# A graph-attention kernel on one core: edge rows turned two slots ahead in two PSUM banks, five node pairs in a slot, 24 finished rows on chip

## The chip, the core and the metric

The kernel runs on one core of a Trainium2 chip. The core has a matrix engine (TensorE, PE in the profile, with its weight loads shown as PEld), VectorE (DVE), ScalarE (ACT), GpSimd (POOL) and the queue engine SyncE (SP). They work side by side and wait for each other through semaphores. The metric is the device time of one execution in microseconds.

## The reference

For 50000 nodes with 256 features and 25000 edges sorted by their target `dst`, the reference computes

```python
q, k, v = x@Wq+bq, x@Wk+bk, x@Wv+bv           # each as 8 heads of 32
e = edge_attr @ We
alpha = sum(q[dst] * (k[src] + e)) / sqrt(32)  # per edge and head
alpha = softmax of alpha over the edges of one dst
out = segment_sum((v[src] + e) * alpha, dst) + (x @ Ws + bs)
result = layernorm(x + out)                    # per node, 256 features
```

## The kernel before, in words

The work has two kinds. **Node work**: the 50000 nodes (padded) are 98 groups of 4 x 128 nodes. A *node pair* is half a group: TensorE multiplies two blocks of 128 nodes by the centred `I + Ws` (8 f32 matmuls, L1145) into bank 6 or 7, VectorE adds the bias (L833), ScalarE squares, VectorE makes the variance (L841), GpSimd its power -0.5 (L540), VectorE scales (L847), and SP stores the finished group. This is the result of every node that has no edge. **Edge work**: the edges are 196 tiles of 128. For a tile, GpSimd gathers the rows of its sources and targets with two indirect DMAs (`gather`, L549) into one of four buffers of `rows_in`. TensorE turns them by four transposes (`turn`, L1157) into PSUM bank 0, ScalarE copies them to `sd` as the high part (`high`, L653), and VectorE subtracts to get the low part (`low`, L868). TensorE then makes keys and values (`project_kv`), queries (`project_q`, L1165). VectorE and ScalarE form scores, group maxima and sums for four tiles at a time, and eight slots after its products a tile is summed by `aggregate` (L1165, L1176, L1177). `take_z` (L990), `square_z` (L694), and once in four tiles `variance_of` (L998), `root` on GpSimd (L569) and `offsets` (L1004) normalise it; `normalise` (L704) writes 128 finished rows into `zout`, a ring of `RZ` = 36 places, and `scatter` (L577) sends them with an indirect DMA to the nodes, over what the node work stored there. So the scatters begin only when every node group is stored, from slot 48 on, five in four slots until they have caught up with the finished rows (from slot 175 on, one a slot).

The order on each engine is written out by hand, as *slots* s from -2 to 215, one edge tile entering in each. TensorE's slot s is: `turn(s+1)`, pair 0, `aggregate(s-8)`, pair 1, `project_kv(s)`, pair 2, `project_q(s)`, once in four slots each `turn_alpha` and `turn_weights`, pair 3. After 14 pairs in a front part, four pairs go into every slot, so that the 196 pairs end in slot 43; after it a slot has edge work alone.

VectorE's slot s begins with `take_q(s-1)` (L979). In slots s = 1 mod 4 it goes on with a scan, `values`, a scan and then `variance_of` (L998); later in the slot come `low(s+1)`, in odd slots `low_e` (L875), then `take_z(s-8)`, `low_mv` (L972).

GpSimd's slot s is, in this order: `root(g)` in slots s = 1 mod 4 (it waits for `variance_of` of the same slot), `rstd` of a node pair, `gather(s+4)`, the scatters that are due, and the other node pairs. `gather(t)` also waits until `turn(t-4)` is done, since it writes over the buffer of that tile.

While there are node pairs, GpSimd also gathers rows for later (`gather_ahead(s)` in slot s, 42 tiles: 50, 53, ... 173) into memory, and SP reloads them into `rows_in` in the slot where `gather` would have been (`load_rows`, L475). So two of three tiles between 50 and 173 are gathered in line, and all after 173.

PSUM: bank 0 for the turned rows; 1 and 2 keys and values; 3 (from tile 60 on 3 and 7) queries; 4 (from 60 on 4 and 6) sums; 5 the small ones; 6 and 7 node pairs. `turn(t)` waits until `low(t-1)` has read bank 0.

At slot 147 VectorE does `mark_entries` (L1021 to L1036), preparation for the end of the kernel, in one piece.

Of the kernel before, what the change touches and what calls it, by code (L numbers as in the profile page):

```python
# [7 lines left out]
P = 128  # L8
D = 256
KC = D // P  # L10
# [6 lines left out]
EG = 4  # L17
# [3 lines left out]
TILES = EDGE_GROUPS * EG  # L21
# [17 lines left out]
RQ, RK = 1, 2  # L39
RD = 10  # L40
RSAME = 10
RV = 8
RMV = 3
RZ = 36
LAG = 8
FLAG_STEPS = 7
FRONT = 14
PER_SLOT = 4
SIGNALS = 12
SCATTER_FROM = 48  # L50
LATE = 11
SLOTS_FIRST = 7
FLAGS_FROM = 8
MARKS_FROM = 40
BOTH = 60
AHEAD, AHEAD_FROM, AHEAD_STEP = 42, 50, 3

# [27 lines left out]
def build(nc, xt, xrows, et, slots, dst_row, flag_rows, cols, edge_ends, entry_cols, entry_row,  # L85
# [4 lines left out]
    with ExitStack() as ctx:  # L90
# [39 lines left out]
        staged = rows_in[:, RIN:]  # L130
        sd = [sb(f"sd{i}", [P, 2 + RD, D], F32R) for i in range(2)]
        kv = sb("kv", [P, RK, 2 * H, HC])
# [31 lines left out]
        flat = area[:].rearrange("p n d -> p (n d)")  # L164
        late = flat[:, (RV + RMV + 2 * EG + LATE) * D:]
        target_row = late[0:EG * H, 0:EDGE_GROUPS * P].bitcast(I32)
        target = target_row.rearrange("p (g e) -> p g e", e=P)
        bias_kvq = flat[:, 0:3 * D]
        early = flat[:, (RV + RMV + 2 * EG) * D:]
        marks = early[:, 0:7 * TILES].rearrange("p (n t) -> p n t", t=TILES)  # L170
        assert 7 * TILES <= LATE * D
        col_i, end_i, inner = marks[:, 0:2].bitcast(I32), marks[:, 2:4].bitcast(I32), marks[:, 4:7]
# [102 lines left out]

        turn_b, kv_b, small_b = bank[0], bank[1:3], bank[5]
        aT_ps = small_b[0:EG * H, 0:P]
# [11 lines left out]
        def entry_bank(b):  # L289
            return (bank[0], bank[1], bank[2], bank[3])[b][0:EW, 0:D]  # L290

        def z_bank(t):
            return bank[4 + t % 2 * 2 if t >= BOTH else 4][:, 0:D]

        def q_bank(t):
            return bank[3 + t % 2 * 4 if t >= BOTH else 3][:, 0:Q]

# [40 lines left out]
        def extra(p):  # L338
            if p >= FRONT:
                n, m = 1 + (p - FRONT - FLAGS_FROM) // 4, (p - FRONT - MARKS_FROM) // 2  # L340
                if p % 4 == 0 and 1 <= n < FLAG_STEPS:
# [7 lines left out]

        assert (MARKS_FROM + 6) / PER_SLOT < LAG + 7  # L350
        assert FLAGS_FROM == 2 * PER_SLOT and FLAG_STEPS < LAG + 7 + LATE

# [174 lines left out]
        def _(pool):  # L527
# [54 lines left out]
            def edge_slot(s):  # L582
                if s == -2:
                    pool.wait_ge(prepared, 1)
                    for t in range(RIN - 2):
                        gather(t)
                g = group_at(s, LAG + EG + 1)
                if g is not None:
                    root(g)
                p = pair_at(s - 1, 3)  # L590
                if p is not None:
                    node_pair(p)
                gather(s + RIN)
# [24 lines left out]
        def _(act):  # L618
# [27 lines left out]
            def high(t):  # L646
                if not is_tile(t):
                    return
                act.wait_ge(turned, t + 1)
                over(act, kv_mm, t - 1)  # L650
                over(act, z_mm, t - RD + 1)
                src, dst = t % 2, 2 + t % RD
                nc.scalar.copy(sd[0][:, src:dst + 1:dst - src, :],  # L653
                               turn_b[:].rearrange("p (i d) -> p i d", i=2)).then_inc(high_ready, 1)

# [52 lines left out]
            def edge_slot(s):  # L708
                high(s + 1)
                g = group_at(s, 5)  # L710
                if g is not None:
                    weigh(g)
                for at_slot, k in ((s - 1, 3), (s, 0)):
                    p = pair_at(at_slot, k)
                    if p is not None:
                        node_pair(p)
# [21 lines left out]
        def _(dve):  # L738
# [123 lines left out]
            def low(t):  # L862
                if not is_tile(t):
                    return
                dve.wait_ge(high_ready, t + 1)
                src, dst = t % 2, 2 + t % RD
                hi, lo = (a[:, src:dst + 1:dst - src, :] for a in sd)
                nc.vector.tensor_tensor(lo, turn_b[:].rearrange("p (i d) -> p i d", i=2), hi.bitcast(F32),  # L868
                                        ALU.subtract).then_inc(low_ready, 1)
# [105 lines left out]
            def take_q(t):  # L975
                if is_tile(t):
                    dve.wait_ge(q_mm, t + 1)
                    over(dve, prod_ready, t - RQ + 1)
                    nc.vector.tensor_tensor(q[:, t % RQ, :], q_bank(t), bias_q[:], ALU.add).then_inc(q_copied, 1)  # L979

# [77 lines left out]
            def edge_slot(s):  # L1058
# [22 lines left out]
                if den_g is not None:  # L1081
                    share_out(den_g)
                messages(s - 7)
                scores(s - 1)
                low(s + 1)
                if pair_at(s, 0) is not None:
# [47 lines left out]
        def _(pe):  # L1134
# [15 lines left out]
            def turn(t):  # L1150
                if not is_tile(t):
                    return
                pe.wait_ge((gathered if ahead_of(t) is None else reloaded)[t % RIN], arrivals(t) * 32)
                over(pe, low_ready, t)
                for i in range(2):
                    for c in range(KC):
                        ins = nc.tensor.transpose(turn_b[:, (i * KC + c) * P:(i * KC + c + 1) * P],  # L1157
                                                  rows_in[:, t % RIN, i, c * P:(c + 1) * P], ident[:])
                ins.then_inc(turned, 1)
# [9 lines left out]
            def aggregate(t):  # L1169
                if not is_tile(t):  # L1170
                    return
                over(pe, z_copied, t - 1 if t > BOTH else t)
                product(z_bank(t), [a[:, 2 + t % RD, :] for a in sd], w_s, True, False)
                pe.wait_ge(same_ready, t + 1)
# [5 lines left out]
            def project_kv(t):  # L1180
# [3 lines left out]
                over(pe, kv_copied, t - 1)  # L1184
                product(kv_b[t % 2][:], [a[:, t % 2, :] for a in sd], w_kv, True, False)
                pe.wait_ge(e_low, t // 2 + 1)
# [3 lines left out]
            def project_q(t):  # L1190
                if not is_tile(t):
                    return
                over(pe, q_copied, t - 1 if t > BOTH else t)
                product(q_bank(t), [a[:, 2 + t % RD, :] for a in sd], w_q, True, True).then_inc(q_mm, 1)

# [12 lines left out]
            def edge_slot(s):  # L1208
# [3 lines left out]

                turn(s + 1)
                pair(0)
# [87 lines left out]
```

## Time and profile before

| | |
|---|---|
| median of 3 runs | 1255.53 us (1254.89 to 1256.41) |
| the profiled execution, its own time | 1255.81 us |
| span in that profile, first to last instruction | 1254.0 us |
| TensorE busy | 1207.1 us, 96% |
| VectorE busy | 1072.2 us, 85% |
| GpSimd busy | 857.3 us, 68% |
| ScalarE busy | 739.1 us, 59% |

Busy time of TensorE is from the start of the first to the modelled end of the last of overlapping matmuls, so "busy" is not its peak rate. GpSimd's busy time leaves out about 0.3 us that it spends between two DMA instructions (shown as idle, released by "issue"). Lines of the kernel are written L549 and so on.

### The profile page before, as it was taken

How to read it: one execution, taken by the hardware profiler on the slowest of the kernel's cores; microseconds unless marked ns; L12 is line 12 of the kernel's file. 1: busy time of each engine (PE TensorE's matmuls, PEld its weight loads, DVE VectorE, ACT ScalarE, POOL GpSimd, SP SyncE). 2: the span in 40 equal slices, each digit the busy share in tenths (PEclk: the TensorE clock that was granted, in tenths of full speed). 3: DMA queues.
4: the chain of work that ended last, by engine and by line, in shares of the span. 5: the costliest groups of instructions: out<-in, count | busy, mean ns of one | idle time of the engine just before them, and what ended most of it. 6: DMA issues, size and time to landing. Idle time of an engine off the chain costs nothing. (4 is left out here: it accounts for less than half of the span.)

```text
span 1254.0 us, 26980 instructions
## 1 busy us (share of the span) xinstructions
PE 1207.1 (96%) x7635; PEld 1096.9 (87%) x7635; DVE 1072.2 (85%) x3333; ACT 739.1 (59%) x2165; POOL 857.3 (68%) x748
## 2 busy tenths in 40 slices
PE   7799999999999999999999999999999999999983
PEld 6588888888888988889999999999999899999872
DVE  4789888787878878799999999999999999999983
ACT  2544455556555555566666666666666566666661
POOL 1556756566556656656877878778787677878865
PEclk9899999999999999999999999999999999999996
DMA  6799888888888888853444445455445444434311
GB/s 200 274 294 327 304 282 285 277 267 276 277 272 284 269 278 264 285 169 104 120 117 140 123 125 136 128 149 142 124 142 141 136 116 154 146 127 137 113 62 45
DMA packets 113803, 238.61 MB, mean 190 GB/s; under 512 B 31669, under 2 KB 46201, under 8 KB 113656
## 3 DMA queue, kind: packets, MB, share of 16 engines
q1 hardware_dynamic: 85240, 167.55, 40.6%
q0 software_dynamic: 28416, 69.35, 19.1%
q8 instruction: 63, 1.03, 0.4%
q14 instruction: 84, 0.69, 0.2%
HBM read 156.07 MB, written 88.80 MB: 195 GB/s over the span
## 5 line engine op out<-in xcount | busy, mean ns | idle before, releaser
L549 POOL DMA_INDIRECT rows_in<-xrows_dram,slot x308 | 372.7, 1210 | 85.4 <-issue 82.1
L1145 PE MATMUL bank<-w_y,xT 128*128 128x256 f32 x1568 | 372.0, 383 | 16.9 <-DVEq L760 9.0
L1145 PEld LDWEIGHTS bank<-w_y,xT 128*128 128x128 f32 x1568 | 288.0, 192 | 51.6 <-DVEq L760 9.0
L1165 PE MATMUL bank<-w_kv,sd 128*128 128x512 f32 x1176 | 311.1, 400 | 0.0
L577 POOL DMA_INDIRECT out_dram<-area,where x196 | 218.1, 1113 | 60.5 <-issue 56.0
L643 ACT ACTIVATE square<-y 128x256 f32<-128x256 f32 x392 | 159.7, 409 | 169.1 <-DVE var L841 107.5
L1165 PEld LDWEIGHTS bank<-w_kv,sd 128*128 128x128 f32 x1176 | 211.4, 189 | 35.6
L653 ACT CAST sd<-bank 128x512 fp32r<-128x512 f32 x196 | 115.0, 587 | 160.2 <-PE bank L1157 158.6
L1165 PE MATMUL bank<-w_s,sd 128*128 128x256 f32 x1176 | 191.0, 298 | 0.4 <-DVE area L990 0.4
L833 DVE TENSOR_TENSOR y<-bank,bias_s 128x512 f32<-128x512 f32 x196 | 134.1, 684 | 63.9 <-PE bank L1145 63.7
L540 POOL TENSOR_TENSOR rstd<-var,half 128x4 f32<-128x4 f32 x98 | 115.6, 1180 | 102.6 <-DVE var L841 100.3
L1165 PE MATMUL bank<-w_q,sd 128*128 128x264 f32 x1176 | 183.0, 291 | 0.0
L1165 PEld LDWEIGHTS bank<-w_e,e_part 128*128 128x128 f32 x1176 | 166.7, 189 | 15.9
L1165 PE MATMUL bank<-w_e,e_part 128*128 128x256 f32 x1176 | 170.4, 281 | 0.0
L1165 PEld LDWEIGHTS bank<-w_q,sd 128*128 128x128 f32 x1176 | 158.5, 189 | 2.2
L1165 PEld LDWEIGHTS bank<-w_s,sd 128*128 128x128 f32 x1176 | 155.3, 190 | 2.6 <-DVE area L990 0.7
L668 ACT COPY kv<-bank 128x512 f32<-128x512 f32 x196 | 114.2, 583 | 61.0 <-PE bank L1165 57.6
L562 POOL DMA_INDIRECT rows_in<-xrows_dram,slot x84 | 85.6, 1018 | 83.4 <-DMA ahead<-rows_in 62.3
L868 DVE TENSOR_TENSOR sd<-bank,sd 128x512 fp32r<-128x512 f32 x196 | 132.1, 674 | 0.0
L1157 PE MATMUL bank<-ident,rows_in 128*128 128x128 f32 x784 | 119.9, 276 | 2.5 <-DMA rows_in<-xrows_dram,slot 1.3
L979 DVE TENSOR_TENSOR q<-bank,bias_q 128x264 f32<-128x264 f32 x196 | 83.0, 424 | 41.0 <-PE bank L1165 40.6
L704 ACT ACTIVATE area<-area,offset,rstd 128x256 f32<-128x256 f32 x196 | 116.8, 598 | 1.8 <-DVE offset L1004 1.8
(119 smaller groups left out, 1727.5 us busy)
## 6 DMA issues: line engine op xcount, KB each, us to landing
xT<-xt_dram SPq DMA_DIRECT2D x98, 512.0 KB, 4.5
out_dram<-y SPq DMA_DIRECT2D x98, 512.0 KB, 3.9
eT<-et_dram SPq DMA_DIRECT2D x98, 256.0 KB
dst_all<-dst_row_dram SPq DMA_DIRECT2D x49, 256.0 KB
ahead<-rows_in SPq DMA_DIRECT2D x42, 256.0 KB, 4.8
rows_in<-ahead SPq DMA_DIRECT2D x84, 128.0 KB, 2.6
rows_in<-xrows_dram,slot POOLq DMA_INDIRECT x392, 4.0
out_dram<-area,where POOLq DMA_INDIRECT x196
```

Source lines behind the costliest of these rows:

```text
L540: nc.gpsimd.tensor_tensor(rstd[u % 3][:], var[u % 2][:], half[:], ALU.pow).then_inc(rstd_ready, 1)
L549: nc.gpsimd.indirect_dma_start(out=rows_in[:, t % RIN, i, :], out_offset=None, in_=xrows, in_offset=bass.IndirectOffsetOnAxis(ap=slot[:, t ...
L577: nc.gpsimd.indirect_dma_start(out=out, out_offset=bass.IndirectOffsetOnAxis(ap=where[:, t:t + 1], axis=0), in_=zout[:, t % RZ, :], in_off ...
L643: nc.scalar.activation(square[j % 2][:], y[:, u % RY, j, :], ACT.Square, accum_out=ssq[u % 2][:, j:j + 1]).then_inc(squared, 1)
L653: nc.scalar.copy(sd[0][:, src:dst + 1:dst - src, :], turn_b[:].rearrange("p (i d) -> p i d", i=2)).then_inc(high_ready, 1)
L668: nc.scalar.copy(kv[:, t % RK, :, 0:C], kv_b[t % 2][:].rearrange("p (h c) -> p h c", c=C)).then_inc(kv_copied, 1)
L704: nc.scalar.activation(zout[:, t % RZ, :], z_sb[:, t % (2 * EG), :], ACT.Identity, bias=offset[g % 2][:, j:j + 1], scale=rstd2[g % 2][:, j ...
L833: nc.vector.tensor_tensor(y[:, u % RY, 2 * b:2 * b + 2, :], node_bank(p)[:].rearrange("p (j d) -> p j d", j=2), bias_s[:].unsqueeze(1).to_ ...
L868: nc.vector.tensor_tensor(lo, turn_b[:].rearrange("p (i d) -> p i d", i=2), hi.bitcast(F32), ALU.subtract).then_inc(low_ready, 1)
L1145: ins = nc.tensor.matmul(node_bank(p)[:, i * D:(i + 1) * D], xT[:, u % RX, c, 2 * b + i, :], w_y[:, c, :], start=(c == 0), stop=(c == KC - 1))
L1157: ins = nc.tensor.transpose(turn_b[:, (i * KC + c) * P:(i * KC + c + 1) * P], rows_in[:, t % RIN, i, c * P:(c + 1) * P], ident[:])
L1165: ins = nc.tensor.matmul(to, rows[a][:, c * P:(c + 1) * P], weights[b][:, c, :], start=(first and n == 0), stop=(last and n == len(terms) ...
```

## The change

1. `LEAD_FROM = 44`: up to slot 43 `turn(s+1)` stands in slot s as before; in slot 44 both `turn(45)` and `turn(46)`; from slot 45 on `turn(s+2)`. `high` and `low` move with it. Two banks are used in turn for tiles over 44 (0 and 6), and `turn(t)` waits for `low(t-2)` instead of `low(t-1)`. `sd` has three places for the rows that are used soon (RS = 3) and 11 for those used late. `gather(s+4)` and `load_rows(s+4)` stay where they are in GpSimd's and SP's slot s, and `rows_in` still has four buffers.
2. The queries have bank 3 alone, also after tile 60; the sums have banks 4 and 7.
3. Five node pairs in a slot, so that the 196 pairs end in slot 34. The fifth stands at the end of TensorE's slot; ScalarE and GpSimd do it at the start of the next, VectorE after `share_out` of the next.
4. 36 tiles instead of 42 are gathered ahead (50, 53, ... 155), as there are fewer slots with node pairs.
5. The scatters begin in slot 38 instead of 48, five in four slots; they have caught up in slot 125 instead of 175.
6. `zout` has 24 places instead of 36; `normalise(t)` waits for the scatter of tile t-24. The flags of segment starts, loaded early, lie in the memory of `z_sb` and `zout` (`late`, `marks`).

```diff
-RD = 10
+RS, RD = 3, 11
-RZ = 36
+RZ = 24
-PER_SLOT = 4
+PER_SLOT = 5
-SCATTER_FROM = 48
-LATE = 11
+SCATTER_FROM = 38
-FLAGS_FROM = 8
-MARKS_FROM = 40
+FLAGS_FROM = 10
+MARKS_FROM = 50
-AHEAD, AHEAD_FROM, AHEAD_STEP = 42, 50, 3
+LEAD_FROM = 44
+AHEAD, AHEAD_FROM, AHEAD_STEP = 36, 50, 3
...
-        late = flat[:, (RV + RMV + 2 * EG + LATE) * D:]
+        late = flat[:, (RV + RMV) * D:]
-        early = flat[:, (RV + RMV + 2 * EG) * D:]
-        marks = early[:, 0:7 * TILES].rearrange("p (n t) -> p n t", t=TILES)
+        marks = late[:, EDGE_GROUPS * P:EDGE_GROUPS * P + 7 * TILES].rearrange("p (n t) -> p n t", t=TILES)
...
+        def turn_bank(t):
+            return bank[6 if t > LEAD_FROM and t % 2 else 0]
+
         def z_bank(t):
-            return bank[4 + t % 2 * 2 if t >= BOTH else 4][:, 0:D]
-        def q_bank(t):
-            return bank[3 + t % 2 * 4 if t >= BOTH else 3][:, 0:Q]
+            return bank[4 + t % 2 * 3 if t >= BOTH else 4][:, 0:D]
+        q_b = bank[3][:, 0:Q]
+
+        def turned_in(s):
+            return [s + 1] if s < LEAD_FROM else [s + 1, s + 2] if s == LEAD_FROM else [s + 2]
...
     GpSimd, edge_slot
-                p = pair_at(s - 1, 3)
-                if p is not None:
-                    node_pair(p)
+                for k in (3, 4):
+                    if pair_at(s - 1, k) is not None:
+                        node_pair(pair_at(s - 1, k))
                 gather(s + RIN)
...
     ScalarE, high and edge_slot
-                over(act, kv_mm, t - 1)
+                over(act, kv_mm, t - RS + 1)
...
-                high(s + 1)
+                for t in turned_in(s):
+                    high(t)
-                for at_slot, k in ((s - 1, 3), (s, 0)):
+                for at_slot, k in ((s - 1, 3), (s - 1, 4), (s, 0)):
...
     VectorE, edge_slot
                 if den_g is not None:
                     share_out(den_g)
+                if pair_at(s - 1, 4) is not None:
+                    node_pair(pair_at(s - 1, 4))
                 messages(s - 7)
                 scores(s - 1)
-                low(s + 1)
+                for t in turned_in(s):
+                    low(t)
...
     TensorE, turn, project_q and edge_slot
-                over(pe, low_ready, t)
+                if t == LEAD_FROM + 1:
+                    pe.wait_ge(biased, 2 * NODE_GROUPS)
+                over(pe, low_ready, t - 1 if t > LEAD_FROM + 1 else t)
...
-                over(pe, q_copied, t - 1 if t > BOTH else t)
-                product(q_bank(t), [a[:, 2 + t % RD, :] for a in sd], w_q, True, True).then_inc(q_mm, 1)
+                over(pe, q_copied, t)
+                product(q_b, [a[:, RS + t % RD, :] for a in sd], w_q, True, True).then_inc(q_mm, 1)
...
-                turn(s + 1)
+                for t in turned_in(s):
+                    turn(t)
                 pair(0)
                 aggregate(s - LAG)
...
                 pair(3)
+                pair(4)
```

## Rows read from the trace of the kernel before

**Rows 1.** The page: busy time and count, granted clock of TensorE in 40 slices.
```profile
PE 1207.1 (96%) x7635; PEld 1096.9 (87%) x7635; DVE 1072.2 (85%) x3333; ACT 739.1 (59%) x2165; POOL 857.3 (68%) x748
PEclk9899999999999999999999999999999999999996
```
**Rows 2.** The transposes of L1157 (four a tile) in three stretches: us, PE and PEld busy.
```profile
101.84:525.04 423.20, 22.80 (x152) 19.04 (x152) 1.00 0.84 282
610.99:783.55 172.56, 24.56 (x160) 18.26 (x160) 1.00 0.46 126
1098.73:1184.90 86.17, 12.28 (x80) 9.12 (x80) 1.00 0.41 130
```
**Rows 3.** TensorE in order of time (start, us): slots 65, 67, 69 begin.
```profile
636.81 0.60 PE L1157 MATMUL bank<-ident,rows_in 128*128 128x128 f32 x4
...
645.53 0.66 PE L1157 MATMUL bank<-ident,rows_in 128*128 128x128 f32 x4
...
654.07 0.60 PE L1157 MATMUL bank<-ident,rows_in 128*128 128x128 f32 x4
```
**Rows 4.** TensorE in order of time where it waited: slots 46 and 148.
```profile
553.96 0.63 PE L1157 MATMUL bank<-ident,rows_in 128*128 128x128 f32 x4 [0.67 <-DVE sd L868]
555.00 0.98 PE L1165 MATMUL bank<-w_s,sd 128*128 128x256 f32 x6 [0.42 <-DVE area L990]
...
1001.48 0.28 PE L1199 MATMUL bank<-ident,alpha 128*32 128x128 f32 x1 [2.30 <-DVE alpha L900]
...
1003.65 2.76 PE L1165 MATMUL bank<-w_kv,sd 128*128 128x512 f32 x6
```
**Rows 5.** VectorE in order of time, slot 65.
```profile
636.90 0.43 DVE L979 TENSOR_TENSOR q<-bank,bias_q 128x264 f32<-128x264 f32 x1 [0.94 <-PE bank L1165]
...
638.22 0.13 DVE L998 TENSOR_SCALAR vare<-z_ssq 128x4 f32<-128x4 f32 x1
...
640.28 0.67 DVE L875 TENSOR_TENSOR e_part<-eT,e_part 128x512 fp32r<-128x512 f32 x1
...
641.23 0.41 DVE L972 TENSOR_TENSOR mv_part<-area,mv_part 128x256 fp32r<-128x256 f32 x1
```
**Rows 6.** GpSimd in order of time: slot 65, then slot 69.
```profile
638.44 1.29 POOL L569 TENSOR_TENSOR rstd<-vare,half 128x4 f32<-128x4 f32 x1 [1.63 <-DVE vare L998]
639.94 2.22 POOL L549 DMA_INDIRECT rows_in<-xrows_dram,slot  x1 [0.20 <-issue]
642.46 1.67 POOL L549 DMA_INDIRECT rows_in<-xrows_dram,slot  x1 [0.30 <-issue]
...
658.32 1.08 POOL L549 DMA_INDIRECT rows_in<-xrows_dram,slot  x1 [0.19 <-issue]
659.70 1.68 POOL L549 DMA_INDIRECT rows_in<-xrows_dram,slot  x1 [0.30 <-issue]
```
**Rows 7.** GpSimd's second gathers of tiles 193 and 195, and TensorE's turns that waited.
```profile
1187.48 0.96 POOL L549 DMA_INDIRECT rows_in<-xrows_dram,slot  x1 [0.30 <-issue]
1190.25 0.65 PE L1157 MATMUL bank<-ident,rows_in 128*128 128x128 f32 x4 [0.21 <-DMA rows_in<-xrows_dram,slot]
1195.28 1.00 POOL L549 DMA_INDIRECT rows_in<-xrows_dram,slot  x1 [0.30 <-issue]
1198.90 0.42 PEld L1157 LDWEIGHTS bank<-ident,rows_in 128*128 128x128 f32 x4 [0.18 <-DMA rows_in<-xrows_dram,slot]
```
**Rows 8.** The gathers of L549 from tile 175's first to just before tile 195's: us, POOL busy.
```profile
1100.30:1193.95 93.65, 44.93 (x40) 1.00 0.40 126
```
**Rows 9.** The page: DMA issues, KB each, median us from issue to landing.
```profile
rows_in<-ahead SPq DMA_DIRECT2D x84, 128.0 KB, 2.6
rows_in<-xrows_dram,slot POOLq DMA_INDIRECT x392, 4.0
```
**Rows 10.** The page: groups of instructions, busy us, mean ns, idle before and its releasers.
```profile
L549 POOL DMA_INDIRECT rows_in<-xrows_dram,slot x308 | 372.7, 1210 | 85.4 <-issue 82.1 <-PE bank L1157 2.4 <-ACT area L704 0.6
L577 POOL DMA_INDIRECT out_dram<-area,where x196 | 218.1, 1113 | 60.5 <-issue 56.0
```

More of the change, by code:

```diff
@@ L130, in build @@
         staged = rows_in[:, RIN:]
-        sd = [sb(f"sd{i}", [P, 2 + RD, D], F32R) for i in range(2)]
+        sd = [sb(f"sd{i}", [P, RS + RD, D], F32R) for i in range(2)]
         kv = sb("kv", [P, RK, 2 * H, HC])
@@ L168, in build @@
         bias_kvq = flat[:, 0:3 * D]
-        early = flat[:, (RV + RMV + 2 * EG) * D:]
-        marks = early[:, 0:7 * TILES].rearrange("p (n t) -> p n t", t=TILES)
-        assert 7 * TILES <= LATE * D
+        marks = late[:, EDGE_GROUPS * P:EDGE_GROUPS * P + 7 * TILES].rearrange("p (n t) -> p n t", t=TILES)
+        assert EDGE_GROUPS * P + 7 * TILES <= (2 * EG + RZ) * D
         col_i, end_i, inner = marks[:, 0:2].bitcast(I32), marks[:, 2:4].bitcast(I32), marks[:, 4:7]
@@ L274, in build @@
         t_out = sem("t_out")
-        turn_b, kv_b, small_b = bank[0], bank[1:3], bank[5]
+        kv_b, small_b = bank[1:3], bank[5]
         aT_ps = small_b[0:EG * H, 0:P]
@@ L339, in extra @@
             if p >= FRONT:
-                n, m = 1 + (p - FRONT - FLAGS_FROM) // 4, (p - FRONT - MARKS_FROM) // 2
-                if p % 4 == 0 and 1 <= n < FLAG_STEPS:
+                n, m = 1 + (p - FRONT - FLAGS_FROM) // PER_SLOT, (p - FRONT - MARKS_FROM) // 2
+                if (p - FRONT) % PER_SLOT == 0 and 1 <= n < FLAG_STEPS:
                     return [("flags", n)]
@@ L350, in build @@
         assert (MARKS_FROM + 6) / PER_SLOT < LAG + 7
-        assert FLAGS_FROM == 2 * PER_SLOT and FLAG_STEPS < LAG + 7 + LATE
+        assert FLAGS_FROM == 2 * PER_SLOT and FLAG_STEPS < LAG
         block = ctx.enter_context(nc.Block())
@@ L649, in high @@
                 act.wait_ge(turned, t + 1)
-                over(act, kv_mm, t - 1)
+                over(act, kv_mm, t - RS + 1)
                 over(act, z_mm, t - RD + 1)
-                src, dst = t % 2, 2 + t % RD
+                src, dst = t % RS, RS + t % RD
                 nc.scalar.copy(sd[0][:, src:dst + 1:dst - src, :],
-                               turn_b[:].rearrange("p (i d) -> p i d", i=2)).then_inc(high_ready, 1)
+                               turn_bank(t)[:].rearrange("p (i d) -> p i d", i=2)).then_inc(high_ready, 1)
             def high_e(m):
@@ L865, in low @@
                 dve.wait_ge(high_ready, t + 1)
-                src, dst = t % 2, 2 + t % RD
+                src, dst = t % RS, RS + t % RD
                 hi, lo = (a[:, src:dst + 1:dst - src, :] for a in sd)
-                nc.vector.tensor_tensor(lo, turn_b[:].rearrange("p (i d) -> p i d", i=2), hi.bitcast(F32),
+                nc.vector.tensor_tensor(lo, turn_bank(t)[:].rearrange("p (i d) -> p i d", i=2), hi.bitcast(F32),
                                         ALU.subtract).then_inc(low_ready, 1)
@@ L978, in take_q @@
                     over(dve, prod_ready, t - RQ + 1)
-                    nc.vector.tensor_tensor(q[:, t % RQ, :], q_bank(t), bias_q[:], ALU.add).then_inc(q_copied, 1)
+                    nc.vector.tensor_tensor(q[:, t % RQ, :], q_b, bias_q[:], ALU.add).then_inc(q_copied, 1)
             def take_z(t):
@@ L1153, in turn @@
                 pe.wait_ge((gathered if ahead_of(t) is None else reloaded)[t % RIN], arrivals(t) * 32)
-                over(pe, low_ready, t)
+                if t == LEAD_FROM + 1:
+                    pe.wait_ge(biased, 2 * NODE_GROUPS)
+                over(pe, low_ready, t - 1 if t > LEAD_FROM + 1 else t)
                 for i in range(2):
                     for c in range(KC):
-                        ins = nc.tensor.transpose(turn_b[:, (i * KC + c) * P:(i * KC + c + 1) * P],
+                        ins = nc.tensor.transpose(turn_bank(t)[:, (i * KC + c) * P:(i * KC + c + 1) * P],
                                                   rows_in[:, t % RIN, i, c * P:(c + 1) * P], ident[:])
@@ L1172, in aggregate @@
                 over(pe, z_copied, t - 1 if t > BOTH else t)
-                product(z_bank(t), [a[:, 2 + t % RD, :] for a in sd], w_s, True, False)
+                product(z_bank(t), [a[:, RS + t % RD, :] for a in sd], w_s, True, False)
                 pe.wait_ge(same_ready, t + 1)
@@ L1184, in project_kv @@
                 over(pe, kv_copied, t - 1)
-                product(kv_b[t % 2][:], [a[:, t % 2, :] for a in sd], w_kv, True, False)
+                product(kv_b[t % 2][:], [a[:, t % RS, :] for a in sd], w_kv, True, False)
                 pe.wait_ge(e_low, t // 2 + 1)
```

## The prediction

> **What bounds the kernel now.** I read the page's first two parts, then the transposes of TensorE in stretches, which count the slots, then TensorE, VectorE and GpSimd in order of time within one slot, and last GpSimd's gathers at the end. TensorE is busy for 96% of the span, and its granted clock is full in nearly every slice [rows 1]. Busy time alone could hide waits, so I look for the length of a slot. In the stretch from 611.0 to 783.6 us there are 160 transposes, 40 tiles: 172.56 / 40 = 4.31 us a slot of pure edge work. In the stretch with four pairs a slot there are 38 tiles: 423.2 / 38 = 11.14 us, so a pair costs (11.14 - 4.31) / 4 = 1.71 us [rows 2]. Within the edge stretch TensorE's matmuls follow each other without a wait, so 4.31 us is TensorE's own work, and the total of this work is not changed by how many pairs go into a slot: five a slot give 12.9 us and end nine slots sooner. The kernel is bound by TensorE. What can be won is only its waits. After the start I find these large ones: 0.67 and 0.42 us at the hand-over from node to edge work (VectorE is behind with `low` and `take_z`), 2.30 us before the turn of the scores in slot 148 (VectorE is held by `mark_entries`), with a half clock after it, in which a block of keys and values takes 2.76 us [rows 4], and about 1 us in all in the last ten tiles, where the gathered rows have not landed [rows 7]. What can be lost is more: an engine off the path that has less room than it seems. GpSimd, 68% busy [rows 1], is that engine.
>
> **The change part by part.**
>
> *The lead of two slots (1), on TensorE's side.* The wait of `turn` for `low`, and that of `project_kv` for `low`, get a slot more of room. In the stretch of 40 slots nothing of the kind is waited for [rows 2, 3], so this gains nothing there. At the hand-over it gives nothing, since the lead begins only at slot 44. In slot 148 the wait is for the scores of VectorE, which the lead does not touch: 0. That queries have one bank (2) makes `project_q` wait there for `take_q`, but in the same stall, since the scores stand behind `take_q` on VectorE: 0.
>
> *The lead, on GpSimd's side.* Here is the cost. `gather(t)` stays in GpSimd's slot t-4, but the rows are now turned in slot t-2 instead of t-1: 2 x 4.31 = 8.63 us after the slot's start instead of 12.94. Take t = 69, slot 65, which TensorE begins at 636.81 [rows 3]. VectorE takes the queries at 636.90 and makes `vare` at 638.22 [rows 5]; GpSimd waited 1.63 us for it, makes the root at 638.44, and then the two gathers, which end at 644.13, 7.3 us after the slot's start [rows 6]. From the end of the second gather to the turn that waited for it, two rows show 1190.25 - 1188.44 = 1.8 us and 1198.90 - 1196.28 = 2.6 us [rows 7]; the page's median of 4.0 us from issue, with 1.0 for the instruction itself, would be 3.0 [rows 9]. So these rows land 9.1 to 9.9 us (10.3 by the page's median) after the slot's start; needed then: 8.6. In slot 69 the root was not waited for, and the gathers end at 661.38, also 7.3 us after 654.07 [rows 3, 6]. The late tiles are t = 1 mod 4 gathered in line, since only their slot begins with a root tied to VectorE: of 57, 61, ... 153 these are 17. That is 0.5 to 1.3 us each, up to 1.7 by the page; I take 1.15, near the upper row, as other tiles are late at times as well: 17 x 1.15 = 19.5 us, bounds 0 and 29. A wait does not repay itself: VectorE's `vare` is tied to TensorE's slot, so the next such slot starts the same chain. `turn` is first in TensorE's slot and everything behind it (`aggregate`, `project_kv`, `project_q`) waits with it. That the buffer of `rows_in` comes free a slot sooner gives nothing back: GpSimd waited for that only 2.4 us in the whole run [rows 10]. The reloaded tiles, 2.6 us to landing [rows 9], are issued by SP and stay in time: 0.
>
> The gathers of that slot are long: 2.22 and 1.67 us, where others take 0.96 to 1.00 [rows 6, 7]. They lie beside VectorE's L875 at 640.28 and L972 at 641.23 [rows 5], which read two operands from the on-chip memory. The Trainium skill (GPSIMD Engine Reference, section 1, Specifications) says that GpSimd shares its interfaces to this memory with VectorE and is in contention with instructions that have two inputs there; the trace agrees with 2.22 against 1.00 us. By this rule the stretching stays, since the change leaves those two instructions where they are in the slot. Were it gone, the pair would take 2 x (1.0 + 0.3) = 2.6 instead of 4.2 us, land by 8.3 us at most, and this term would be 0.
>
> *36 tiles ahead instead of 42 (4).* From tile 156 on all 40 tiles are gathered in line, before only the last 22. The trace shows what such a stretch costs GpSimd: from the first gather of tile 175 to that of tile 195 it takes 93.65 us for 20 tiles, 4.68 us each [rows 8], with one scatter a slot, while TensorE made 20 slots in 86.17 us, 4.31 each [rows 2]. It lived on the slack of a three-slot lead and had used it up at the end [rows 7]. Now the lead is a slot (4.31 us) less, and this is more than what is left, so TensorE goes at GpSimd's pace: 40 x (4.68 - 4.31) = 14.8 us, less the 1 us already lost before: 13.8. Bounds: 5 (only what is over a slack of 8.6 us) and 18 (both gathers now and then stretched).
>
> *Scatters from slot 38, hand-over, 24 rows (5, 6).* In slots 38 to 45 all tiles are gathered in line and five scatters fall on four slots, which did not come together before. By the rows of gathers (44.93 / 40 = 1.12 and 0.3 for issue [rows 8]) and scatters (1.11 and 0.3 [rows 10]) GpSimd needs 2 x 1.42 + 1.25 x 1.41 + 1.5 / 4 = 5.0 us a slot against 4.31: 8 slots give 5.5 us of backlog, and one gather ahead in slot 35 (2.6 us) adds to it. Then at slot 44 the lead shrinks. Against the slack of the 3-slot lead I count 3 us of waits; bounds 0 and 6. `normalise(24)` to `(27)` wait for scatters issued only one slot before; ScalarE is 59% busy [rows 1] and absorbs most: within the same bounds. Later the ring is never full.
>
> *Five pairs a slot (3).* VectorE, ScalarE and GpSimd have 5/4 of the node work in 12.9 / 11.1 of the time, and the slots stay TensorE's: 0. At the start one more pair lies before the first turn, which waited a little for its rows: -0.5 (bounds -1 and +1). The flags' new place (6) moves no instruction: 0.
>
> **Sum.** -0.5 + 19.5 + 13.8 + 3 = 35.8 us on the profiled execution's 1255.8: 1291.6. It stands 0.3 us above the median of the runs, so I say 1291. The own range of this case is 1276 to 1304.
>
> **The rivals.**
> - *The gathers come in time in the middle.* If GpSimd, freed by the earlier `turned` and the new places of the scatters, meets VectorE's long reads less, the 17 waits vanish and the end stretch and hand-over remain: 1255.5 + 13.8 + 3 = 1272, down to 1264 with the lower bounds. For it: a pair without stretching takes 2.6 us. Against: both slots that I looked at end at 7.3 us although they began 1.1 us apart.
> - *The clock falls with the waits.* After the 2.30 us wait the keys took 2.76 instead of some 1.5 us, 1.2 lost [rows 4]. If each of the 17 waits did this: 17 x 1.2 = 20 more, 1311. Against: the waits of 0.67 and 0.42 us at the hand-over were followed by full clock [rows 1], and mine are nearer to those.
> - *Faster.* GpSimd's place is set by the freed buffer after all, the rows land a slot sooner with it, and the lead then covers VectorE's lateness at the hand-over and the late rows of the end: 1255.5 - 0.67 - 0.42 - 1 - 0.5 - 1 (part of the stall of slot 148) = 1251 to 1252. It decides if the gathers of t = 1 mod 4 end less than 6 us after their slot's start. Against it stands the 1.63 us wait for `vare`, which no buffer shortens.
> - *The change does nothing measurable*: TensorE's work alone sets the time and GpSimd keeps up just so: 1255.
>
> **How the numbers follow.** Chances: forecast 0.66 (1291), gathers in time in the middle 0.14 (1272), clock 0.09 (1311), faster 0.06 (1251), nothing 0.05 (1255). The range reaches from 1264 to 1312: it holds the forecast and the two neighbours in most of their width, and leaves the last two out. Faster by over 0.2% 0.06, within 0.2% (2.5 us, about what a measurement of this kernel can tell) 0.05, slower 0.89.
>
> **What would show it right or wrong.** Right: between tiles 57 and 153 the turns of t = 1 mod 4 have idle time in front of them, ended by the DMA of `rows_in`, about 1 us each, and the slots in between are 4.31 us; 40 tiles from 156 on take 4.6 to 4.8 us each; the total of TensorE's waits for `rows_in` grows from under 4 us to over 30; the node stretch is 12.9 us a slot. Wrong: edge slots of 4.31 us throughout; or half clock in rows of the middle; or a wait for VectorE (`low`, queries) or for ScalarE at the head of the list; or GpSimd's root in slots 1 mod 4 coming before 1.4 us after the slot's start.

## The result

The changed kernel takes 1303.29 us (median of 8 runs, 1300.42 to 1307.13), the kernel before 1255.27 us on the same chips: a ratio of 1.0386, 95% interval 1.0371 to 1.0401. It is 3.9% slower; the prediction said slower, 1291 us with a range of 1264 to 1312. The profiled execution has a span of 1300.9 us, 46.9 more than before.

The page of the changed kernel: busy time, granted clock, and the row of the transposes (L1157 before is L1169 now), whose columns are those of [rows 10].
```profile
PE 1214.2 (93%) x7635; PEld 1098.0 (84%) x7635; DVE 1074.6 (83%) x3333; ACT 733.2 (56%) x2165; POOL 847.0 (65%) x748
PEclk9899999999999999999999999999999999999996
L1169 PE MATMUL bank<-ident,rows_in 128*128 128x128 f32 x784 | 121.0, 277 | 37.3 <-DMA rows_in<-xrows_dram,slot 35.2
```
Against [rows 1] the work is the same: as many matmuls (7635) and the same clock in every slice. TensorE is busy for 7.1 us more (1214.2 against 1207.1) and idle for 39.8 us more (1300.9 - 1214.2 = 86.7 against 46.9), so the loss is mostly waiting. What is new is the last row: TensorE sits idle for 37.3 us before transposes, and 35.2 of them are ended by the landing of gathered rows.

The transposes in three stretches, as in [rows 2]: 25 slots with five node pairs, then tiles 57 to 154, and the last 40 tiles.
```profile
113.17:433.77 320.60, 15.00 (x100) 12.52 (x100) 1.00 0.84 287
601.15:1056.97 455.82, 61.05 (x392) 44.01 (x393) 0.99 0.44 124
1056.97:1240.18 183.21, 24.79 (x160) 17.95 (x160) 1.00 0.41 124
```
The first has 100 / 4 = 25 slots, 320.6 / 25 = 12.82 us each: TensorE's own pace, as expected of five pairs at 1.71 us. The second has 98 tiles in 455.8 us, 4.65 us a slot; the kernel before took 427.2 us (4.36 a slot, the stall of slot 148 included) for the same 98 tiles. The third has 40 tiles at 4.58.

One late tile of the changed kernel, in order of time: VectorE and GpSimd in slot 65, then the starts of TensorE's slots 65, 66 and 67 (start, us, operation).
```profile
648.56 0.14 DVE L1005 TENSOR_SCALAR vare<-z_ssq 128x4 f32<-128x4 f32 x1
650.62 0.67 DVE L882 TENSOR_TENSOR e_part<-eT,e_part 128x512 fp32r<-128x512 f32 x1
651.56 0.41 DVE L979 TENSOR_TENSOR mv_part<-area,mv_part 128x256 fp32r<-128x256 f32 x1
```
```profile
648.78 1.29 POOL L575 TENSOR_TENSOR rstd<-vare,half 128x4 f32<-128x4 f32 x1 [1.61 <-DVE vare L1005]
650.27 2.21 POOL L555 DMA_INDIRECT rows_in<-xrows_dram,slot  x1 [0.20 <-issue]
652.78 1.67 POOL L555 DMA_INDIRECT rows_in<-xrows_dram,slot  x1 [0.30 <-issue]
```
```profile
647.27 0.66 PE L1169 MATMUL bank<-ident,rows_in 128*128 128x128 f32 x4
651.52 0.60 PE L1169 MATMUL bank<-ident,rows_in 128*128 128x128 f32 x4
657.72 0.66 PE L1169 MATMUL bank<-ident,rows_in 128*128 128x128 f32 x4 [1.60 <-DMA rows_in<-xrows_dram,slot]
...
659.60 2.66 PE L1177 MATMUL bank<-w_kv,sd 128*128 128x512 f32 x6
```
Measured from the slot's start at 647.27 (now the turn of tile 67), these are the rows that [rows 5, 6] show for the same slot before, to some 0.1 us. GpSimd waits for `vare` of that slot, makes the root, and its two gathers end at 654.45, 7.2 us after the start. They are tile 69's rows, now turned first thing in slot 67. The turn comes at 657.72, after 1.60 us of waiting, 3.3 us after the second gather's end. Of the 16 late tiles of this kind between 57 and 153, 15 have such a pair of gathers (2.2 and 1.7 us), which end 7.1 to 7.3 us after the slot's start, and 8.4 in the case of tile 153.

### The profile page after: what moved, and what is told of

Its sections match the earlier page's. It is cut to its first block and busy times, and to the rows that moved or that the text cites. A ratio compares the mean times of both kernels' runs of the same rounds, so it can differ in the third digit from the quotient of the medians.

```text
span 1300.9 us, 26970 instructions
## 1 busy us (share of the span) xinstructions
PE 1214.2 (93%) x7635; PEld 1098.0 (84%) x7635; DVE 1074.6 (83%) x3333; ACT 733.2 (56%) x2165; POOL 847.0 (65%) x748
## 3 DMA queue, kind: packets, MB, share of 16 engines
q8 instruction: 63, 1.03, 0.3%
## 5 line engine op out<-in xcount | busy, mean ns | idle before, releaser
L555 POOL DMA_INDIRECT rows_in<-xrows_dram,slot x320 | 375.7, 1174 | 89.1 <-issue 83.9
L1155 PE MATMUL bank<-w_y,xT 128*128 128x256 f32 x1568 | 366.0, 383 | 18.3 <-DVEq L767 8.9
L583 POOL DMA_INDIRECT out_dram<-area,where x196 | 227.2, 1159 | 64.2 <-issue 55.5
L1177 PEld LDWEIGHTS bank<-w_kv,sd 128*128 128x128 f32 x1176 | 211.4, 189 | 35.2
L546 POOL TENSOR_TENSOR rstd<-var,half 128x4 f32<-128x4 f32 x98 | 105.5, 1077 | 149.8 <-DVE var L848 148.7
L1169 PE MATMUL bank<-ident,rows_in 128*128 128x128 f32 x784 | 121.0, 277 | 37.3 <-DMA rows_in<-xrows_dram,slot 35.2
L1169 PEld LDWEIGHTS bank<-ident,rows_in 128*128 128x128 f32 x784 | 89.8, 141 | 49.1 <-DMA rows_in<-xrows_dram,slot 41.7
```

Source lines behind the costliest of these rows:

```text
L546: nc.gpsimd.tensor_tensor(rstd[u % 3][:], var[u % 2][:], half[:], ALU.pow).then_inc(rstd_ready, 1)
L555: nc.gpsimd.indirect_dma_start(out=rows_in[:, t % RIN, i, :], out_offset=None, in_=xrows, in_offset=bass.IndirectOffsetOnAxis(ap=slot[:, t ...
L583: nc.gpsimd.indirect_dma_start(out=out, out_offset=bass.IndirectOffsetOnAxis(ap=where[:, t:t + 1], axis=0), in_=zout[:, t % RZ, :], in_off ...
L1155: ins = nc.tensor.matmul(node_bank(p)[:, i * D:(i + 1) * D], xT[:, u % RX, c, 2 * b + i, :], w_y[:, c, :], start=(c == 0), stop=(c == KC - 1))
L1169: ins = nc.tensor.transpose(turn_bank(t)[:, (i * KC + c) * P:(i * KC + c + 1) * P], rows_in[:, t % RIN, i, c * P:(c + 1) * P], ident[:])
L1177: ins = nc.tensor.matmul(to, rows[a][:, c * P:(c + 1) * P], weights[b][:, c, :], start=(first and n == 0), stop=(last and n == len(terms) ...
```

## The experiments

For each run I compare where TensorE stands when it starts `project_kv` of a tile, since this is the same place of the program with and without the lead. The table gives, from the start times in the traces, how many us later than the kernel before (541.2, 595.2, 1022.4, 1204.5, end 1254.0). Single profiled executions differ by some 1 us in the start of the kernel (-1.1 to +1.6 in variants that don't touch it), so differences between columns say more than one cell. The profiled execution of e2 was the slower of two (1299.4 and 1293.4 us), and so was that of e6 (1286.1 and 1278.6), so their rows stand 3 to 4 us above their medians.

| run | median us | tile 43 | tile 55 | tile 153 | tile 195 | end |
|---|---|---|---|---|---|---|
| changed kernel | 1303.3 | 4.9 | 7.4 | 36.0 | 45.1 | 46.9 |
| e1, without the lead | 1266.7 | 4.0 | 3.5 | 1.9 | 8.0 | 9.4 |
| e7, e1 with 36 rows on chip | 1263.1 | 3.2 | 1.2 | 0.8 | 6.1 | 8.5 |
| e2, the lead on the kernel before | 1296.4 | 1.1 | 2.7 | 34.9 | 46.6 | 43.6 |
| e3, changed, gather ahead of root | 1270.7 | 3.3 | 3.1 | 6.6 | 11.8 | 13.1 |
| e4, changed, five buffers | 1265.6 | 4.7 | 4.2 | 2.6 | 7.5 | 9.3 |
| e6, changed, low_e early | 1282.3 | 5.5 | 5.3 | 23.3 | 28.1 | 30.3 |
| e8, before, one query bank | 1254.6 | 0.9 | 0.9 | -0.4 | -0.3 | -1.3 |
| e10, before, marks in steps | 1252.5 | -1.1 | -1.1 | -5.7 | -3.4 | -4.6 |
| e5, before, gather ahead of root | 1259.3 | 0.6 | 0.8 | -0.5 | 3.4 | 2.2 |
| e9, e10 and e5 together | 1252.7 | -0.2 | 0.0 | -4.7 | -2.0 | -3.2 |
| e11, e10 with 44 tiles ahead | 1251.3 | 1.6 | 1.9 | -2.7 | -2.6 | -2.9 |

**e1: the changed kernel without the lead.**
```diff
-LEAD_FROM = 44
+LEAD_FROM = 1000
```


> The changed kernel with LEAD_FROM = 1000: rows are turned one slot ahead to the end, all else as changed (five pairs a slot, 24 rows on chip, scatters from slot 38, 36 tiles ahead). Theory A, the lead took a slot (4.31 us) from the gathers: the waits of turn for rows_in between products 55 and 153 go (28.6 us more there than in the kernel before; at most 3 more now), the stretch 153 to 195 loses 4 to 9 us less its slack, front and hand-over stay at about +5: 1262 to 1268 us. Theory B, the moved load (five pairs, earlier scatters, fewer tiles ahead) makes the loss and not the lead: it stays within 5 us of the changed kernel, 1298 to 1305.

Measured: 1266.73 us, 1.0087 (1.0057 to 1.0116) of the kernel before. Transposes of e1, the stretch from 594 to 1027 us.
```profile
594.00:1027.00 433.00, 60.80 (x396) 45.15 (x397) 1.00 0.47 133
```
Between the products of tiles 55 and 153 there are 98 slots in 425.6 us, 4.34 each, 1.6 us less than in the kernel before, where the changed kernel loses 28.6. Of the 46.9 us, 37.5 go with one constant. Theory B falls for all but 9.4 us.

**e2: the lead alone, on the kernel before.**
```diff
-RD = 10
+RS, RD = 3, 11
-RZ = 36
+RZ = 32
-SIGNALS = 12
+SIGNALS = 8
-SCATTER_FROM = 48
-LATE = 11
+SCATTER_FROM = 46
+LATE = 7
+LEAD_FROM = 48
...
-                turn(s + 1)
+                for t in turned_in(s):
+                    turn(t)
```


> The kernel before with the lead alone (turn two slots ahead from slot 48, banks 0 and 6, sd with 3 and 11 places, queries in one bank): four pairs a slot and 42 tiles ahead as before. For the memory the ring of finished rows has 32 places instead of 36, with 8 signals, and the scatters begin in slot 46. Theory A: waits for rows_in of 1.2 to 2 us for each in-line tile t = 1 mod 4 from 57 on, some 25 us by product 153; the last 22 in-line tiles at GpSimd's pace, 22 x 0.37 = 8 us: 1284 to 1294. Theory B: within 5 us of the kernel before, 1250 to 1260.

Measured: 1296.41 us, 1.0319 (1.0257 to 1.0381), the median of two executions, 2.4 us over the upper expectation. The waits of e2 (who waited for whom: us in total, times, longest).
```profile
PE bank L1167 <- DMA rows_in<-xrows_dram,slot: 37.1, 32, 2.2
```
The lead costs the old kernel as much as the new one, with four pairs a slot, 42 tiles ahead and scatters from slot 46. So it is not the company of the other edits that makes it dear. The granted clock of this run fell to half (0.50) for 3.4 us in four places between tiles 66 and 151, against two in the changed kernel (shown below); that is part of what lies over the expectation.

**e3: the gather ahead of the root in GpSimd's slot.**
```diff
-                g = group_at(s, LAG + EG + 1)
-                if g is not None:
-                    root(g)
...
                 gather(s + RIN)
+                g = group_at(s, LAG + EG + 1)
+                if g is not None:
+                    root(g)
```


> The changed kernel, but GpSimd's slot does gather(s+4) ahead of root(g), so that this gather no longer stands behind the wait for vare. Theory A, with its chain as read (wait for vare, root, two gathers stretched beside VectorE's reads): the gathers of t = 1 mod 4 end 2.6 to 4 us after their slot's start instead of 7.3, the middle waits go, the end stretch stays at GpSimd's pace (4.6 to 4.7 us a slot) as far as it was: 1270 to 1280. Rival C, GpSimd's total load (about 97% of a slot in the middle) sets the pace and the order in its slot does not matter: 1298 to 1305. Rival D: the root coming 3 us later delays offsets and the finished rows, a new wait of ScalarE or VectorE: above 1305.

Measured: 1270.73 us, 1.0115 (1.0073 to 1.0157). GpSimd of e3, slot 65, which TensorE begins at 641.46.
```profile
641.79 0.98 POOL L555 DMA_INDIRECT rows_in<-xrows_dram,slot  x1 [0.31 <-issue]
643.08 1.26 POOL L555 DMA_INDIRECT rows_in<-xrows_dram,slot  x1 [0.30 <-issue]
644.35 1.14 POOL L575 TENSOR_TENSOR rstd<-vare,half 128x4 f32<-128x4 f32 x1
```
The gathers end at 644.34, 2.9 us after the start of the slot instead of 7.2, and the pair takes 2.6 us instead of 4.2. The lead is still two slots. The loss from tile 55 to 153 falls from 28.6 to 3.5 us. Rival C, GpSimd's total load as the pace of the middle, falls: the work is the same and only its order changed. Rival D is not seen here: VectorE's wait for the root in `offsets` is 1.2 us in all, as in the changed kernel.

**e4: five buffers, the lead of the gathers back at three slots.**
```diff
-RIN = 4
+RIN = 5
```


> The changed kernel with five buffers of rows_in instead of four, so that gather(s+5) and load_rows(s+5) stand in slot s: the lead of the gathers over the turn is three slots again. Theory A: as without the lead, the middle waits go (under 3 us), the last 40 tiles lose 40 x 0.37 = 15 us less some 7 us of slack: 1262 to 1270. Theory B and rival C (pace of GpSimd): 1295 to 1305.

Measured: 1265.63 us, 1.0074 (1.0045 to 1.0104). Transposes of e4, the same stretch as e1's.
```profile
594.00:1027.00 433.00, 60.80 (x397) 45.13 (x396) 1.00 0.47 133
```
These are e1's figures to 0.02 us. Turning two slots ahead costs nothing if the gathers move with it, and it also gains nothing: 1265.6 against 1266.7 without it.

**e6: VectorE's two-input read moved off the gathers.**
```diff
+                if s % 2:
+                    low_e((s + 1) // 2)
                 messages(s - 7)
...
                 compare(s)
-                if s % 2:
-                    low_e((s + 1) // 2)
```


> The changed kernel, but VectorE does low_e (two operands from the on-chip memory) before messages and not after compare: in slots 1 mod 4 some 1.7 us sooner, while GpSimd is at the root and not yet at the gathers. Theory S, the 2.2 us of the first gather comes from VectorE's two-input reads: it takes 1.0 to 1.4 us, the rows land about 1 us sooner, the waits of turn in the middle (24 us in 17 tiles) fall to 6 to 14: 1284 to 1294. Rival, these gathers are long for a reason of their own (the place in the slot, the DMA rings): within 3 us of the changed kernel, 1299 to 1305.

Measured: 1282.34 us, 1.0218 (1.0185 to 1.0250), 1.7 us below the range of theory S; the two executions, 1278.6 and 1286.1 us, lie 7.5 apart. GpSimd and VectorE of e6 in slot 65, which begins at 644.22.
```profile
645.86 1.95 POOL L575 TENSOR_TENSOR rstd<-vare,half 128x4 f32<-128x4 f32 x1 [3.07 <-DVE vare L1005]
648.01 1.03 POOL L555 DMA_INDIRECT rows_in<-xrows_dram,slot  x1 [0.20 <-issue]
649.34 0.96 POOL L555 DMA_INDIRECT rows_in<-xrows_dram,slot  x1 [0.30 <-issue]
```
```profile
646.24 0.67 DVE L882 TENSOR_TENSOR e_part<-eT,e_part 128x512 fp32r<-128x512 f32 x1
```
The first gather takes 1.03 us instead of 2.21, the second 0.96 instead of 1.67; the root, now beside `e_part`, takes 1.95 instead of 1.29. The stretching goes with VectorE's instruction to whatever GpSimd does at that time, as the rule cited in the prediction has it (the Trainium skill, GPSIMD Engine Reference, section 1, Specifications). All waits of tiles 1 mod 4 between 57 and 153 are gone. 18 us are left between tiles 55 and 153: 14.8 are waits for rows, all of tiles 2 mod 4, and the clock was half for 3.4 us in two places, after waits of 2.45 and 2.11 us. Two scatters follow the gathers in slots 1 mod 4, and the next gather stands behind them. They stood there in the changed kernel too, but there the wait for tile 69 had put TensorE back, and tile 70 was not waited for. Taking one wait away uncovers the next.

**e7: e1 with 36 rows on chip.**
```diff
-RS, RD = 3, 11
+RS, RD = 2, 10
-RZ = 24
+RZ = 36
-LEAD_FROM = 44
+LEAD_FROM = 1000
```


> As e1_no_lead (the changed kernel without the lead), with 36 finished rows on chip instead of 24. Theory R: ScalarE's waits for scatters at 529 to 545 us (7 us in three places) go, and with them some of the waits of TensorE for VectorE at the hand-over: 0.5 to 2 us less than e1_no_lead up to product 46, 1264.5 to 1266. Rival: those waits of ScalarE are hidden, as VectorE waits at the hand-over for its node work anyway: no difference over 0.3 us up to product 46.

Measured: 1263.12 us, 1.0065 (1.0046 to 1.0084). ScalarE's wait in e1, and TensorE's waits of e1 at the hand-over that e7 does not have.
```profile
ACT area L710 <- DMA out_dram<-area,where: 6.8, 3, 2.9
```
```profile
538.55 0.63 PE L1169 MATMUL bank<-ident,rows_in 128*128 128x128 f32 x4 [0.31 <-DVE sd L875]
539.59 0.97 PE L1177 MATMUL bank<-w_s,sd 128*128 128x256 f32 x6 [0.42 <-DVE area L997]
548.93 0.63 PE L1169 MATMUL bank<-ident,rows_in 128*128 128x128 f32 x4 [0.75 <-DVE sd L875]
549.98 0.97 PE L1177 MATMUL bank<-w_s,sd 128*128 128x256 f32 x6 [0.42 <-DVE area L997]
```
At tile 55 e7 is 1.2 us behind the kernel before, e1 3.5: 2.3 us go with the short ring, by way of ScalarE's three waits for scatters, which e7 does not have, and VectorE's lateness behind them; the four waits above are 1.9 of them. The size is less sure than the rows: profiled executions differ by about 1 us in the start, the intervals of e1 and e7 overlap, and e7 has two and ten places of `sd` instead of three and eleven. Theory R holds, a little over its size.

**e8: queries in one bank, on the kernel before.**
```diff
-            return bank[3 + t % 2 * 4 if t >= BOTH else 3][:, 0:Q]
+            return bank[3][:, 0:Q]
-                over(pe, q_copied, t - 1 if t > BOTH else t)
+                over(pe, q_copied, t)
```


> The kernel before, with the queries in bank 3 alone after tile 60 too (as in the change), nothing else. Theory Q: in slot 148 the one wait of 2.30 us for the scores splits into one before the queries and one before the turn of the scores, together about as long, and no half clock follows: 1.2 to 1.8 us faster, 1253.5 to 1254.5. Rival: the split does not matter, the half clock comes as before: within 0.5 us of the kernel before. Second rival: take_q is late in other slots too and a bank less costs 1 us or more.

Measured: 1254.56 us, 0.9991 (0.9982 to 1.0000). TensorE of e8 at slot 148, beside [rows 4].
```profile
1001.07 1.00 PE L1165 MATMUL bank<-w_q,sd 128*128 128x264 f32 x6 [1.68 <-DVE q L979]
1002.42 0.28 PE L1199 MATMUL bank<-ident,alpha 128*32 128x128 f32 x1 [0.35 <-DVE alpha L900]
1003.10 0.63 PE L1157 MATMUL bank<-ident,rows_in 128*128 128x128 f32 x4 [0.40 <-DVE sd L868]
1004.51 1.53 PE L1165 MATMUL bank<-w_kv,sd 128*128 128x512 f32 x6
```
The wait of 2.30 is split into 1.68 and 0.35, and the keys after it take 1.53 us instead of 2.76. In the profile this is worth 1.3 us, in the medians 0.5, with an interval that just touches none. It is not certain: e7 has the same split waits (1.32, 0.35, 0.40) and still had half clock behind them, while e1, with 1.33, 0.34 and 0.40 at this place, had full clock and keys of 1.53 us. TensorE of e7, clock from 1003.5 to 1006.8 us (seventh column).
```profile
1003.50:1006.80 3.30, 3.30 (x14) 3.01 (x13) 3.30 (x11) 1.93 (x7) 1.43 (x2) 0.50 0.00 0
```
So whether the half clock follows a split wait is not settled here.

**e10: `mark_entries` in 12 steps, on the kernel before.**
```diff
-                if s == MARKS:
-                    mark_entries()
+                if s % 2 == 0 and 0 <= s // 2 - 75 < 12:
+                    mark_entries(s // 2 - 75)
```


> The kernel before, with VectorE's mark_entries cut into 12 steps, one in each even slot from 150 to 172, instead of one block of 4.5 us in slot 147. Theory: the waits at slot 148 (2.30 and 0.40 us) and the half clock behind them (1.2 us) go, each step fits the room of an even slot: 3 to 4.3 us faster, 1251 to 1252.5. Rival: VectorE, 93% busy, has no such room, each step makes TensorE wait 0.1 to 0.4 us later: no gain, 1254 to 1258.

Measured: 1252.52 us, 0.9979 (0.9970 to 0.9988). Up to tile 153 it gains 4.6 us, and gives 2.3 back by tile 195. The waits for rows in e10; before they were 2.2 us by the weight loads.
```profile
PEld bank L1162 <- DMA rows_in<-xrows_dram,slot: 5.3, 6, 1.7
```
My reading is that TensorE's stall at slot 148 had given GpSimd time for the last stretch, in which it is the slower one; e11 tests this.

**e5: the gather ahead of the root, on the kernel before** (the edit of e3).

> The kernel before, but GpSimd's slot does gather(s+4) ahead of root(g). Here the lead is three slots and the rows are late only in the last ten tiles. Theory A: 0.5 to 1 us faster at most, since in the last stretch GpSimd's pace (4.68 us a slot) counts and not its order: 1254.5 to 1255.5. Rival: gathers no longer beside VectorE's two-input reads make the pace itself shorter (4.5 a slot): 1 to 1.5 us faster, waits for rows_in at 0. Other rival: the root 3 us later makes VectorE wait in offsets: 1256 to 1262.

Measured: 1259.26 us, 1.0035 (1.0023 to 1.0047): slower. VectorE of e5 in the last stretch.
```profile
1153.89 0.16 DVE L1004 SCALAR_TENSOR_TENSOR offset<-z_sum,rstd 128x4 f32<-128x4 f32 x1 [2.40 <-POOL rstd L569]
...
1190.34 0.16 DVE L1004 SCALAR_TENSOR_TENSOR offset<-z_sum,rstd 128x4 f32<-128x4 f32 x1 [2.39 <-POOL rstd L569]
```
Where GpSimd is late, the root is late with it, and VectorE, which has no room, waits in `offsets`. These waits are 9.4 us in all, against 2.3 before. Theory A was wrong here, the other rival right. The cure for the short lead is a cost where there is none.

**e9: both.**

> The kernel before with both: mark_entries in 12 steps and gather ahead of root. If the two are independent, the sum of their gains: 1250 to 1252. If the root's delay costs VectorE the room that the steps need: no better than the steps alone.

Measured: 1252.65 us, 0.9976 (0.9967 to 0.9986): no better than the steps alone (1252.52), so the order of GpSimd's slot adds nothing. VectorE waits for the root in `offsets` here too (8.0 us in all), and yet the 4 us that e5 lost are not seen; no run shows why.

**e11: e10 with 44 tiles gathered ahead.**
```diff
-AHEAD, AHEAD_FROM, AHEAD_STEP = 42, 50, 3
+AHEAD, AHEAD_FROM, AHEAD_STEP = 44, 50, 3
```


> As e10_spread (the kernel before with mark_entries in 12 steps), with 44 tiles gathered ahead instead of 42, so that tiles 176 and 179 are reloaded by SP and GpSimd has four gathers less (some 5.7 us) in the last stretch. e10_spread wins 4.6 us at slot 148 and gives 2.3 back in the waits for rows_in of the last ten tiles. Theory: those waits go: 1.5 to 3 us faster than e10_spread, 1249.5 to 1251. Rival: the two more gathers ahead fall into the hand-over (slots 42 and 43) and cost as much there: 1252 to 1254.

Measured: 1251.29 us, 0.9969 (0.9958 to 0.9981). The waits for rows in e11.
```profile
PEld bank L1162 <- DMA rows_in<-xrows_dram,slot: 3.2, 5, 1.8
```
Between tiles 153 and 195 it now loses 0.1 us, where e10 gave back 2.3. It is the fastest version, 4 us below the kernel before and 52 below the changed one. Against e10 the gain is 1.2 us by the medians, and their intervals overlap: not a clear difference. But GpSimd, with four gathers less in the last stretch, hardly holds TensorE back there any more, as the reading of e10 has it.

## Why the prediction was right, point by point

*What bounds the kernel: right.* TensorE's work stayed as it was; 12.82 us a slot with five pairs, against 12.9 said, and the loss is idle time.

*The lead on GpSimd's side: right in its mechanism, too small in its size.* Said: 19.5 us (bounds 0 and 29) in tiles 57 to 153. Of the 17 tiles named, 16 waited, 23.2 us in all by the idle times before their turns, 1.45 each against 1.15. The term that was too small is the landing: I took it from turns at the end of the kernel (1.8 and 2.6 us after the second gather), while for these 16 the turn comes 2.5 to 3.9 us after it, 3.0 on average. This is what the page's median gave, 4.0 - 1.0 = 3.0, which I had as the upper end only. Tile 117 did not wait: its gathers took 1.03 and 1.34 us and ended 5.7 us after the slot's start.

The whole loss in these tiles is larger, 28.6 between the products of tiles 55 and 153 and 1.2 before them (the turn of tile 57 stands ahead of the product of tile 55): 29.8, just over the upper bound. 1.9 us of it are waits of five tiles 2 mod 4. And two of the waits were followed by half clock. TensorE's waits of tiles 121 and 153, then the stretches behind the waits of tiles 69 and 121, the clock in the seventh column.
```profile
897.08 0.74 PE L1169 MATMUL bank<-ident,rows_in 128*128 128x128 f32 x4 [1.98 <-DMA rows_in<-xrows_dram,slot]
1048.44 0.66 PE L1169 MATMUL bank<-ident,rows_in 128*128 128x128 f32 x4 [2.00 <-DMA rows_in<-xrows_dram,slot]
```
```profile
658.60:662.00 3.40, 3.40 (x13) 2.92 (x12) 2.17 (x6) 1.69 (x5) 2.70 (x3) 0.50 0.41 122
897.50:900.90 3.40, 3.40 (x15) 3.11 (x13) 2.17 (x6) 1.88 (x5) 2.71 (x3) 0.50 0.21 67
```
There the keys take 2.66 us (the row at 659.60 above). The two slots at each place are 3.2 and 3.6 us longer than before, of which 1.6 and 2.0 are the waits, so half clock cost 1.6 us each, 3.3 in all: the rival of the clock was true for 2 of the 16 waits. The length of the wait does not tell which: full clock followed the waits of 2.00 us (tile 153) and 2.02 us (tile 141). Against these stand 1.7 us that slot 148 no longer costs. Some 3 us are left, in steps of 0.1 to 0.2 us a slot, whose cause no run shows.

*The rival that the gathers come in time in the middle* was wrong for this kernel, but e3 and e6 show its reasoning: without the stretching (e6) the tiles 1 mod 4 are in time. The second half of what would make it true, the earlier free buffer, counts for nothing: GpSimd waited for a buffer for 3.7 us in the whole changed run and for 2.4 before. Its lower end was added wrongly: with both lower bounds it is 1255.5 + 5 + 0 = 1260.5, not 1264.

*The last 40 tiles: right in kind, too large.* Said 13.8 us; measured 45.1 - 36.0 = 9.1 from tile 153 to 195, and 1.8 more after it. TensorE does go at GpSimd's pace there: GpSimd waits only 2.5 us for the results of other engines in these 183 us. But the pace was 4.58 us a tile (183.21 / 40) and not 4.68. That is not because gathers are stretched less often: they take 1.14 us on average (88.85 / 78), against 1.12 before. The stretch of [rows 8] was not one with one scatter a slot: it has 22 scatters in 20 tiles, the changed one 40 in 40.
```profile
1100.30:1193.95 93.65, 24.95 (x22) 1.00 0.40 126
1056.97:1240.18 183.21, 44.23 (x40) 1.00 0.41 124
```
A tenth of a scatter a tile, at 1.4 us with its issue, is 0.14 us, enough for the difference of 0.10. What share of this term is the lead's is open. Without the lead, but with the rest of the change, the same tiles cost 5.3 us (e7: 6.1 - 0.8) or 6.1 (e1); with the lead and all 42 tiles gathered ahead they cost 11.7 (e2: 46.6 - 34.9). These do not add up to 9.1.

*The hand-over: too small.* Said 3 us, bounds 0 and 6. Measured: 7.4 at tile 55, some 1 of it the start and 1.2 the wait of tile 57, which belongs to the lead's term: 5.2. Of the 7.4, 3.9 go with the lead (7.4 against e1's 3.5), and 2.3 with the ring of 24 rows (e1 against e7). The step that failed is "ScalarE absorbs most": ScalarE waited 7 us for scatters and this came out in TensorE's waits for `low` and `take_z`.

*The start: -0.5 said*, the first turn no longer waits for its rows, but TensorE waits 1.62 us for `xT` at 58.6 us instead; the sum is not clear of the 1 us by which executions differ.

*The marks, one query bank: 0 said.* 1.7 us of gain (33.9 at tile 150 against 35.6 at tile 145), by waits that are split; e8 shows 0.5 to 1.3 us by itself, the cause (the clock) not settled.

The sum of 35.8 was 11 us short: 10 from the middle, 2 from the hand-over, 1 to 2 each from start and tail, less 5 from the last tiles. So it was partly luck that the total came nearer than its parts: the term for the last tiles was too large and hid part of what the middle lacked. Of the signs that were named, the waits of tiles 1 mod 4, the total of the waits (35.2 us) and the node stretch came as said. One sign of being wrong came too, half clock in rows of the middle, in two places; and the last 40 tiles, at 4.58 us, lay just under the 4.6 to 4.8 said.

## What to carry to other kernels

If a consumer moves a slot ahead, move its producer with it, or count what the lead still covers in the slot where the producer starts latest; an average of the slack hides that slot. The engine with 68% busy was the one without room: its chain inside one slot in four (a wait for another engine, a root, two gathers, the landing) was 10.4 us long and the lead went from 12.9 to 8.6. Fewer long stalls of the main engine also seem to take time away from the engines that catch up during them (e10), so look at the next-slowest engine after each gain; e6 shows the same inside one engine, where the next gather is late as soon as the first is not.

## What the runs showed of the hardware

A gather instruction on GpSimd took 1.0 us alone and 2.2 us beside a VectorE subtraction that reads two operands from the on-chip memory (`low_e`, 0.67 us); moved by 1.7 us, the same subtraction left the gather at 1.03 us, and GpSimd's power function beside it took 1.95 us instead of 1.29. To lie beside it is not enough; the place counts to a tenth of a microsecond. After 600 us of the changed kernel, 26 gathers have `low_e` begin 0.2 to 0.6 us after them. In 16 of them it begins 0.31 to 0.35 us after, and they take 1.9 to 2.2 us; the other ten, with it at 0.22 to 0.29 or at 0.38 to 0.57 us, take 1.0. Tile 117, which was in time, is one of the ten. GpSimd, then VectorE.
```profile
871.65 1.03 POOL L555 DMA_INDIRECT rows_in<-xrows_dram,slot  x1 [0.20 <-issue]
```
```profile
872.14 0.67 DVE L882 TENSOR_TENSOR e_part<-eT,e_part 128x512 fp32r<-128x512 f32 x1
```
The turns that waited came 2.5 to 3.9 us (mean 3.0) after the second gather's end in the middle of the changed kernel, and 1.8 to 3.8 us (mean 2.5) in its last 40 tiles. Half clock came after 2 of the 16 waits of 1.0 to 2.0 us, those of 1.60 and 1.98, and not after waits of 2.00 and 2.02; and behind the same split wait at slot 148 in e7 but not in e1. A wait near this length may or may not cost 1.6 us more.
